# Every 56th tile of an edge gather fetched row by row by SyncE

### Which function is being tuned?

```python
h = relu(layernorm(x))
# layer 1 (the deg_inv factors are split over the ends)
m_j = norm[:, None] * (x[to_] + x[to_] * x[from_] @ W1_w.T + W1_b)
out = segment_sum(m_j, to_, num_segments=n)
# layer 2
h_all = einsum('nd,rdf->nrf', h, weight)
msg = h_all[src, rel_type] * norm * sigmoid(gate_all[src, rel_type])[:, None]
out = relu(segment_sum(msg, dst, num_segments=h.shape[0]))
# layer 3
m = sum over r of where(etypes == r, h[src], 0) @ W[r]
neigh = segment_sum(m, dst, num_segments=n_nodes)
```

### What was edited?

In each pass the tiles 52, 108, 164 and so on to 780 (14 of 784) are no longer gathered by GpSimd. SyncE loads their indices into partition 0, reads them into registers 16 at a time, and issues 128 DMAs of one row each into one of two landing buffers; TensorE and ScalarE wait for that buffer instead of the ring's slot. The loops of GpSimd, ScalarE's kept copies and TensorE are unrolled by 112 tiles instead of 8, and the counts that they wait for leave out the assisted tiles. In the preparation VectorE also writes the combined index (node times 8 plus relation) as integers, SyncE stores it to DRAM, and ScalarE waits for these stores ahead of layer 0.

```diff
+ROUND = 112
+ASSISTED = (52, 108)
+PERIOD = ROUND // len(ASSISTED)
+ASSISTS = (EDGE_TILES - ASSISTED[0] - 1) // PERIOD + 1
+LANDED = 16 * P
...
+def gathers_before(k, r):
+
+    return r * (ROUND - len(ASSISTED)) + (k - sum(a < k for a in ASSISTED))
+
+
+def slot_uses(k, r):
+
+    same = [j for j in range(k % RING, ROUND, RING) if j not in ASSISTED]
+    return r * len(same) + sum(j < k for j in same)
...
+        picks = span[0:1, o:o + ASSISTS * P].bitcast(I32)
+        helped = span[:, o + ASSISTS * P:o + ASSISTS * P + 2 * (F + 1)].rearrange("p (k f) -> p k f", k=2)
...
+        def landed(eng, g, k, r, width):
+
+            if k in ASSISTED:
+                n = ASSISTED.index(k)
+                eng.wait_ge(s_helped[n], LANDED * (r + 1 + g["turn"] * len(range(n, ASSISTS, len(ASSISTED)))))
+                return helped[:, n, 0:width]
+            eng.wait_ge(g["rows"][k % RING], 16 * (slot_uses(k, r) + 1))
+            return ring[:, k % RING, 0:width]
...
+            link(v.scalar_tensor_tensor(RI[:, :, 2, :], RI[:, :, 1, :], float(RELS), RI[:, :, 2, :],
+                                        ALU.mult, ALU.add), "code")
...
-                    for name, free in freed:
-                        if name == "step":
-                            reuse(g, free, s, RING)
-                        else:
-                            slot_free(g, free[k], r)
+                    if k in ASSISTED:
+                        return
+                    for free in freed:
+                        reuse(g, free, s, RING)
                     for d, n in written:
                         g.wait_ge(d, n)
-                    g.wait_ge(q["idx"], s + 1)
+                    g.wait_ge(q["idx"], gathers_before(k, r) + 1)
                     waited()
-                    g.indirect_dma_start(ring[:, k, 0:width], None, table,
-                                         bass.IndirectOffsetOnAxis(ap=idx[:, k:k + 1], axis=0)).then_inc(q["rows"][k], 16)
-                staged(g, EDGE_TILES, RING, [(0, body)])
+                    g.indirect_dma_start(ring[:, k % RING, 0:width], None, table,
+                                         bass.IndirectOffsetOnAxis(ap=idx[:, k % RING:k % RING + 1], axis=0)).then_inc(q["rows"][k % RING], 16)
+                staged(g, EDGE_TILES, ROUND, [(0, body)])
...
+            a.wait_ge(s_code, 32)
...
-                    slot_free(a, q["rows"][k], r)
-                    a.activation(idx[:, k:k + 1], col[:, kind, bass.ds(s, 1)], ACT.Copy).then_inc(q["idx"], 1)
+                    if k in ASSISTED:
+                        return
+                    slot_free(a, q["rows"][k % RING], slot_uses(k, r))
+                    a.activation(idx[:, k % RING:k % RING + 1], col[:, kind, bass.ds(s, 1)], ACT.Copy).then_inc(q["idx"], 1)
...
-                    a.wait_ge(q["rows"][k], 16 * (r + 1))
+                    rows_in = landed(a, q, k, r, width)
...
+                staged(a, EDGE_TILES, ROUND, [(0, keep(q, keep_g, width, q["kept"])), (RING, index(q, kind))],
+                       {0: keep_slots}, group=RING)
...
-                    t.wait_ge(g["rows"][k], 16 * (r + 1))
+                    rows_in = landed(t, g, k, r, width)
                     at_least(t, g["added"], s - RING + 1)
-                    t.matmul(ps[k][:, 0:width], onehot[:, k, :], ring[:, k, 0:width], start=True, stop=True).then_inc(g["summed"], 1)
-
-                staged(t, EDGE_TILES, RING, [(0, gathered)])
+                    t.matmul(ps[k % RING][:, 0:width], onehot[:, k % RING, :], rows_in, start=True, stop=True).then_inc(g["summed"], 1)
+
+                staged(t, EDGE_TILES, ROUND, [(0, gathered)])
...
+            sp.wait_ge(dve_step, mark["code"])
+            sp.dma_start(code_d[0:nfull * P].rearrange("(c p i) -> p c i", p=P, i=P), RI[:, 0:CHUNKS - 1, 2, :]).then_inc(s_code, 16)
+            sp.dma_start(code_d[nfull * P:EDGE_TILES * P].rearrange("(p i) -> p i", i=P), RI[0:CTAIL, CHUNKS - 1, 2, :]).then_inc(s_code, 16)
...
+            pick_regs = [sp.alloc_register(f"pick{j}") for j in range(16)]
+
+            def help_gather(g, source, table, last, width, written):
+
+                sp.dma_start(picks, bass.AP(source.tensor, ASSISTED[0] * P, [[0, 1], [PERIOD * P, ASSISTS], [1, P]])).then_inc(s_picks, 16)
+                for d, n in written:
+                    sp.wait_ge(d, n)
+                sp.wait_ge(s_picks, 16 * (g["turn"] + 1))
+
+                def body(n, k, r):
+                    at_least(sp, g["summed"], n * PERIOD - (2 * PERIOD - ASSISTED[0] - 1))
+                    at_least(sp, g["kept"], n * PERIOD - (2 * PERIOD - ASSISTED[0] - 1))
+                    for i in range(0, P, len(pick_regs)):
+                        sp.reg_load(pick_regs, picks[0:1, bass.ds(n * P + i, len(pick_regs))])
+                        for j, reg in enumerate(pick_regs):
+                            at = sp.snap(reg, min_val=0, max_val=last)
+                            sp.dma_start(helped[i + j:i + j + 1, k, 0:width], table[bass.ds(at, 1), 0:width]).then_inc(s_helped[k], 16)
+                staged(sp, ASSISTS, len(ASSISTED), [(0, body)])
...
+            sp.wait_ge(s_code, 32)
+            help_gather(g1, src, t1_d, N - 1, F + 1, [(s_t1d, 16 * len(PARTS))])
             store(d2, t2_d.rearrange("(n r) f -> n (r f)", r=RELS), rel_out, [d2["dve"], d2["act"]])
+            help_gather(gr2, code_d, t2_d, NPAD * RELS - 1, F, table_waits(d2))
             store(d3, t3_d.rearrange("(n r) f -> n (r f)", r=RELS), rel_out, [d3["dve"], d3["act"]])
 
+            help_gather(gr3, code_d, t3_d, NPAD * RELS - 1, F, table_waits(d3))
```

More of the change, by code:

```diff
@@ L118, in staged @@
         with eng.Fori(1, rounds) as r:
-            values = {lead: f(r * unroll + lead, unroll) for lead, f in setups.items()}
+            values = {lead: f(r * unroll + lead, min(group, unroll)) for lead, f in setups.items()}
             for j in range(unroll):
+                if j and j % group == 0:
+                    values = {lead: f(r * unroll + (j + lead), group) for lead, f in setups.items()}
                 for lead, body in stages:
                     body(r * unroll + (j + lead), (j + lead) % unroll, r + (j + lead) // unroll,
-                         *([values[lead][j]] if lead in setups else []))
+                         *([values[lead][j % group]] if lead in setups else []))
         peeled(rounds * unroll, count)
@@ L169, in graph_layers @@
         tile_d = dram("tile_d", (2, EXTRA), I32)
+        code_d = dram("code_d", (EDGE_TILES * P,), I32)
         rows_d = dram("rows_d", (EDGE_TILES, 4 * P))
@@ L254, in graph_layers @@
         ring = span[:, NODE_TILES * F:NODE_TILES * F + RING * 2 * F].rearrange("p (r f) -> p r f", f=2 * F)
+        o = NODE_TILES * F + RING * 2 * F
+        picks = span[0:1, o:o + ASSISTS * P].bitcast(I32)
+        helped = span[:, o + ASSISTS * P:o + ASSISTS * P + 2 * (F + 1)].rearrange("p (k f) -> p k f", k=2)
         K = big[:].rearrange("p (t f) -> p t f", f=F)
@@ L333, in graph_layers @@
         s_key = sem("s_key")
+        s_code = sem("s_code")
+        s_picks = sem("s_picks")
+        s_helped = sems("s_helped", len(ASSISTED))
         s_keys = sems("s_keys", 2)
@@ L353, in graph_layers, with gsems @@
                    summed=sem("att_summed"), added=sem("att_added"), stayed=sem("att_stayed"), pen=sem("att_pen"))
-        def gsems(name):
+        def gsems(name, turn):
             return dict(idx=sem(name + "_idx"), rows=sems(name + "_rows", RING), onehot=sem(name + "_onehot"),
-                        summed=sem(name + "_summed"), added=sem(name + "_added"), kept=sem(name + "_kept"))
-        g1, gr2, gr3 = gsems("g1"), gsems("g2"), gsems("g3")
+                        summed=sem(name + "_summed"), added=sem(name + "_added"), kept=sem(name + "_kept"), turn=turn)
+        g1, gr2, gr3 = gsems("g1", 0), gsems("g2", 1), gsems("g3", 2)
         def dsems(name, *more):
@@ L919, in _ @@
             zero([(dve_step, mark["dinv"]), (p0["inn"], BATCHES)])
-            gather(g1, t1_d[:, :], F + 1, [("step", g1["summed"]), ("step", g1["kept"])], [(s_t1d, 16 * len(PARTS))])
+            gather(g1, t1_d[:, :], F + 1, [g1["summed"], g1["kept"]], [(s_t1d, 16 * len(PARTS))])
             def p1_in(b, k, r, n):
@@ L939, in _ @@
             table_done = table_waits(d2)
-            gather(gr2, t2_d[:, :], F, [("step", gr2["summed"]), ("step", gr2["kept"])], table_done)
+            gather(gr2, t2_d[:, :], F, [gr2["summed"], gr2["kept"]], table_done)
             zero([(p2["x"], XBATCH + 1)])
@@ L943, in _ @@
             table_done = table_waits(d3)
-            gather(gr3, t3_d[:, :], F, [("step", gr3["summed"]), ("step", gr3["kept"])], table_done)
+            gather(gr3, t3_d[:, :], F, [gr3["summed"], gr3["kept"]], table_done)
         @block.scalar
@@ L991, in body @@
                 def body(s, k, r, at):
-                    a.wait_ge(q["rows"][k], 16 * (r + 1))
+                    rows_in = landed(a, q, k, r, width)
```

(6 more changed lines are left out.)

### What did one profiled run look like?

How to read it: one execution, slowest core, us unless ns; L and a number is a source line. 1 busy time by engine, 2 the same in 40 slices (tenths; PEclk the granted TensorE clock), 3 DMA queues, 4 the chain that set the end, 5 groups by cost and what they waited for, 6 DMA issues and landing times.

```text
span 4608.4 us, 85448 instructions
## 1 busy us (share of the span) xinstructions
PE 2934.2 (64%) x9778; PEld 2044.5 (44%) x9778; DVE 2392.3 (52%) x7854; ACT 1654.4 (36%) x6707; POOL 3176.7 (69%) x3352
## 2 busy tenths in 40 slices
PE   5566666666636666666677666666667666666666
PEld 4455656565524433333354343344334343443334
DVE  5577777777654444444465444444446444444444
ACT  3244444444423333333365333333333333333332
POOL 3777777777447777777733777777772677777775
PEclk9677676777655555555587555555558655555555
DMA  4544444444132222222224222222224322222222
GB/s 135 133 129 130 129 128 129 130 128 128 51 65 53 53 53 53 53 53 53 52 84 163 53 52 52 52 53 53 52 52 163 104 52 53 53 53 52 52 52 67
DMA packets 199269, 369.33 MB, mean 80 GB/s; under 512 B 63441, under 2 KB 119449, under 8 KB 199146
## 3 DMA queue, kind: packets, MB, share of 16 engines
q0 software_dynamic: 115776, 265.60, 22.8%
q1 hardware_dynamic: 83370, 102.37, 7.3%
HBM read 301.24 MB, written 66.49 MB: 80 GB/s over the span
## 4 chain that ended last, share of the span: by engine, by line
PE 31%; DMA 29%; issue 15%; POOL 11%; DVE 11%; DVEq 2%; POOLq 1%; SPq 1%; ACT 0%; ACTq 0%
DMA span<-t_d,idx 26%; PE ps L1311 22%; POOL span L900 8%; DVE SUMS L679 4%; DMA span<-qv_d,idx 2%; PE ps L1337 2%; POOL rows L900 2%; PE ps L1338 2%; PE ps L1252 1%; DVE SUMS L629 1%; DVEq L679 1%; PE ps L1210 1%; PE ps L1276 1%; POOL span L888 1%; DVE work L636 1%
## 5 line engine op out<-in xcount | busy, mean ns | idle before, releaser
L888 POOL DMA_INDIRECT span<-t_d,idx x2352 | 2223.2, 945 | 870.8 <-PE ps L1311 659.5
L1311 PE MATMUL ps<-span,onehot 128*128 128x128 f32 (+1 forms) x4704 | 1852.3, 497 | 1155.7 <-DVE SUMS L679 612.1
L1311 PEld LDWEIGHTS ps<-span,onehot 128*128 128x128 f32 x4704 | 1177.0, 311 | 1832.0 <-DVE SUMS L679 1015.6
L994 ACT ACTIVATE rows<-span 128x128 f32 (+1 forms) x2352 | 730.0, 310 | 2039.1 <-DMA span<-t_d,idx 2038.7
L679 DVE TENSOR_TENSOR SUMS<-SUMS,ps 128x128 f32 (+1 forms) x2352 | 679.4, 289 | 1393.6 <-PE ps L1311 1389.3
L505 DVE TENSOR_SCALAR onehot<-iota_row,col 128x128 f32<-128x128 f32 x2352 | 734.4, 313 | 335.8 <-PE ps L1311 332.1
L900 POOL DMA_INDIRECT span<-qv_d,idx x672 | 666.3, 992 | 209.4 <-issue 193.6
L1210 PE MATMUL ps<-big,work 128*128 x1664 | 340.1, 368 | 263.6 <-DVE work L549 262.6
L978 ACT ACTIVATE idx<-col 128x1 int32 (+1 forms) x2352 | 436.9, 187 | 0.1
L1210 PEld LDWEIGHTS ps<-big,work 128*128 128x128 f32 x1664 | 289.9, 262 | 314.4 <-issue 314.4
L1003 ACT ACTIVATE onehot<-iota_row,near 128x128 f32<-128x128 f32 x832 | 287.1, 393 | 302.5 <-PE ps L1252 294.2
(11 more groups left out here) (199 smaller groups left out, 1696.9 us busy)
## 6 DMA issues: line engine op xcount, KB each, us to landing
t_d<-rows SPq DMA_DIRECT2D x98, 512.0 KB, 2.6
span<-t_d,idx POOLq DMA_INDIRECT x2352, 2.5
work<-near_d SPq DMA_DIRECT2D x208, 128.0 KB, 3.1
span<-qv_d,idx POOLq DMA_INDIRECT x672, 2.9
qv_d<-rows SPq DMA_DIRECT2D x49, 128.0 KB, 1.7
rows<-qv_d,idx POOLq DMA_INDIRECT x160, 2.9
t_d<-rows SPq DMA_DIRECT2D x3, 838.5 KB, 15.1
rows<-key_d SPq DMA_DIRECT2D x104, 16.2 KB
```

The lines of the kernel that those rows point to most:

```text
L888: g.indirect_dma_start(ring[:, k, 0:width], None, table, bass.IndirectOffsetOnAxis(ap=idx[:, k:k + 1], axis=0)).then_inc(q["rows"][k], 16)
L994: a.activation(where[:, bass.ds(at, 1), 0:width], ring[:, k, 0:width].rearrange("p (a f) -> p a f", a=1), ACT.Copy).then_inc(done, 1)
L1311: t.matmul(ps[k][:, 0:width], onehot[:, k, :], ring[:, k, 0:width], start=True, stop=True).then_inc(g["summed"], 1)
```

### How fast was the old version?

| | |
|---|---|
| median of 3 runs | 4607.17 us (4602.54 to 4608.91) |
| the profiled execution | 4610.19 us, span 4608.4 us |
| GpSimd busy | 3176.7 us (69% of the span) |
| TensorE matmul busy | 2934.2 us (64%) |
| VectorE busy | 2392.3 us (52%) |
| ScalarE busy | 1654.4 us (36%) |
| gathers of the three passes | 2,352, busy 2223.2 us |
| DMA queue of GpSimd | 115,776 packets, 22.8% of 16 engines' span |
| DMA queue of SyncE | 83,370 packets, 7.3% |

### What did the forecast say?

The prediction took GpSimd to bound the edge passes of layers 1 to 3. From 4607 us it took 52 us for gathers removed and added 3 us for preparation: 4558 us, range 4545 to 4640 us.

### What happened to the run time?

Change in run time: -0.99%.

| | before | after |
|---|---|---|
| median | 4608.04 us (4 runs, 4602.54 to 4609.60) | 4558.62 us (4 runs, 4553.94 to 4565.73) |
| ratio | | 0.9901, 95% interval 0.9886 to 0.9916 |
| the profiled execution | 4610.19 us, span 4608.4 us | 4555.16 us, span 4553.1 us |
| GpSimd busy | 3176.7 us | 3133.8 us |
| DMA queue of SyncE, packets | 83,370 | 95,022 |

The account below looks back on a forecast made before the run.

Parts of the forecast that it names:

- one fixed period: Edge passes of layers 1 to 3: GpSimd takes 1.25 us per gathered tile, so 784 tiles cost about 980 us a pass.
- the gap's named releaser, TensorE: Gaps before gathers put down to TensorE are no real wait: a gather lands in two tiles, a slot returns after eight.
- The slack of the others: In the edge passes TensorE, VectorE and ScalarE still do 784 tiles and have the slack for it.
- 0.54 us per row: SyncE's allowance in the edge passes: 128 one-row transfers within 55 gathers or 69 us.
- the estimate of 0.4 us: SyncE's time per row in the edge passes, with register loading and address, which fits the allowance of 0.54 us.
- The way to slower that the forecast named: Register loads and address arithmetic bring SyncE's row to 0.65 us, kernel about 5160 us; chance of slower overall 0.22.
- 3 us on the preparation: Before the layers: one added VectorE operation and two stores cost about 3 us.
- the main term of the forecast: Edge passes: 42 tiles taken from GpSimd at 1.25 us each save 52.5 us that lie on the path.

### Why was the prediction right?

**The cause.** GpSimd's issue of gathers, one per 1.25 us, set the length of the three edge passes, and the change takes 42 of 2,352 gathers from it: 42 x 1.25 = 52.5 us. In the traces the three passes, from first to last gather, shrank from 2936.2 to 2882.9 us, by 53.3 us; the median fell from 4608.04 to 4558.62 us. The number of gathers is the cause, not what came with it: with the new loops, the new waits and all of SyncE's transfers in place but every tile still gathered by GpSimd, the kernel took 4605.51 us (1.0009 of the time before); with 21 gathers removed it took 4578.02 us, and with 42 removed and nothing fetched in their place, so that the sums of these tiles are left out, 4555.07 us.

**The pace of GpSimd.** The forecast read 945 ns of busy time and a gap of 0.30 us as one fixed period and refused to believe the gap's named releaser, TensorE. That was right. In the first gathers of a pass, when slots are still free, the gap is already 0.30 us; in the traces of the kernels before and after it is 0.30 to 0.32 us in front of every gather of the passes but the first of each, which waits for the table; and in the run with every tile gathered by GpSimd it is 0.30 us behind TensorE and behind no releaser alike. A real wait looked different: when SyncE's rows came late, with every 48th tile assisted, GpSimd sat idle for 6.17 us at a stretch.

**The slack of the others.** The forecast said that TensorE, VectorE and ScalarE can take the extra tiles in their idle time. They did: where an assisted tile arrived late TensorE multiplied three tiles within 1.66 us, and GpSimd, which may run eight slots ahead, never felt it: its gaps there stay at 0.30 to 0.32 us.

**SyncE keeps up, but the margin was overrated.** The forecast allowed 0.54 us per row and estimated 0.4 us from the 0.25 to 0.51 us that small transfers hold the queue. The trace shows 225 ns for the issue and 29 and 44 ns for the address, but 0.41 us from row to row within 16 rows; the load of 16 registers takes 1.14 us on top, 0.07 us per row. With the steps around it that makes 0.51 us per row over a whole pass (919.10 us for 1,792 rows), 65.7 us per tile, where 55 gathers give it 69 us: a margin of 3 us, where the estimate of 0.4 us (51 us per tile) left 18. The estimate had counted the issue and left too little for the register loads and the steps between instructions. The way to slower that the forecast named was thus close: with every 48th tile assisted the kernel took 4868.34 us (1.058 of the time before), since SyncE then needs 65.7 us per tile and 47 gathers last 58.8 us, and the chain of waits runs through SyncE for 38% of the span.

**What it costs elsewhere.** The forecast put 3 us on the preparation, with no row behind it, and no run shows this term. The added VectorE operation takes 1.09 us in the trace, and the two stores hold SyncE's queue for 0.38 and 0.54 us. The first pass began at 1319.4 us, against 1321.0 us before; but with the same preparation it began between 1306.7 and 1312.6 us in the four other runs, so that 3 us could not be seen there. The run with nothing removed was 0 to 0.19% slower than the kernel before, 0 to 9 us. The transfers don't slow the gathers (948 ns in the mean in that run, 949 ns in the run without any transfer); what else it is, if anything, stays open.

So the mechanism and the main term of the forecast hold; that the forecast of 4558 us and the 4558.62 us measured agree to a microsecond is chance, since single runs lay between 4554 and 4566 us.

On the two kinds of transfer, the Trainium skill, page "DMA: Bandwidth & Descriptors", section "SWDGE vs HWDGE vs iDMA", says that GpSimd computes the descriptors of its DMAs in software, while those of SyncE are made by dedicated hardware, which never touches GpSimd's path. What the traces show is that the two don't disturb each other here: a gather's mean is 945 ns before and after, with 5,376 transfers of SyncE beside it after. What makes the descriptors no run here shows.

### What carries over to other kernels?

When an engine's issue of gathers is the pace of a loop, count gathers, not bytes: each one moved to an idle queue is worth its full period, here 1.25 us, until the other queue's own period is used up. That bytes don't count shows in layer 0 of the kernel before, where a gather of 128 rows fetches rows of 256 numbers instead of 128 or 129, and its median is still 947 ns with the same gap of 0.30 us (a gather of more or fewer than 128 rows wasn't timed):

```profile
L900 POOL DMA_INDIRECT span<-qv_d,idx x672: 942/947/1518, 121.4 to 1192.4; - x168
```

```profile
1151.55 0.95 POOL L900 DMA_INDIRECT span<-qv_d,idx  x1 [0.30 <-issue]
```

The exchange is a poor one: SyncE takes 65.7 us for a tile that costs GpSimd 1.25 us, over 50 times as long, and it pays only since SyncE was idle. By these two numbers every 54th tile is about as far as one queue goes (53 x 1.25 = 66.3 us; an estimate, not run), so every 56th takes nearly all of it. Work out the second period from everything that its instruction stream does per row, register loads and address arithmetic with it, and over a whole pass rather than its first tile, because past the limit the loss is steep: from every 56th to every 48th tile the time went from 0.990 to 1.058 of the original. A gap that has the same length whichever engine is named as its releaser, as here, is better read as a cost of the issue than as a wait.

### What did the runs show of the hardware?

A DMA of one row of 128 or 129 numbers (0.5 KB) with its address in a register holds SyncE's queue for 225 ns (224 to 329), about as long as the shortest transfers with constant addresses at the kernel's start (0.23 to 0.29 us), but the rows follow each other only every 0.41 us, and every 0.51 us over a pass. A load of 16 registers from SBUF takes 1.14 us. GpSimd's time per gather isn't touched by 5,376 such transfers on another queue (945 ns in the mean before and after).

The longer loops show in the traffic for instructions (queue, kind: packets, MB, share of 16 engines), in the new kernel:

```profile
q14 instruction: 491, 4.02, 0.3%
```

There were 80 packets and 0.66 MB of this before; the run with the same loops and no gather removed, at 1.0009 of the time before (1.0000 to 1.0019), shows that the loops with their waits and SyncE's transfers cost 0.2% at most.

Something of it does show on ScalarE. In the new kernel it stands for 3.3 to 3.6 us, four times in each pass, and nothing that the profile shows releases it; the stops lie 137 us apart, the time of one turn of the loop (110 gathers). The kernel before has no such stop, the run without any fetch by SyncE has the same. Why ScalarE stops there isn't shown. The ring's slots hide it, since GpSimd goes on with gaps of 0.30 us. One of the stops, and GpSimd at that time:

```profile
1595.84 0.19 ACT L1016 ACTIVATE idx<-col 128x1 int32 x1
1599.44 0.31 ACT L1032 ACTIVATE rows<-span 128x129 f32 x1 [3.42 <-issue]
```

```profile
1597.86 0.94 POOL L923 DMA_INDIRECT span<-t_d,idx  x1 [0.30 <-PE ps L1349]
1599.11 0.94 POOL L923 DMA_INDIRECT span<-t_d,idx  x1 [0.30 <-issue]
1600.36 0.94 POOL L923 DMA_INDIRECT span<-t_d,idx  x1 [0.30 <-ACT idx L1016]
```
